# Scaling the values by sine on ScalarE instead of VectorE, in a linear-attention block with a mixture of experts

## The chip, the cores and the metric

The kernel runs on one core of a Trainium2 chip. The metric is the device time of one execution in microseconds (us); of several runs the median is taken. The engines of the core are TensorE (PE in the profile, its weight loads PEld), VectorE (DVE), ScalarE (ACT), GpSimd (POOL) and SyncE (SP), which here only issues transfers.

## The reference

One block on 2048 tokens of width 128, in float32: a causal linear attention with cosine weights, then a feed-forward layer of 8 experts of which each token takes the best two. Of the attention this is what matters:

```
Q, K, V = x@Wq + bq, x@Wk + bk, x@Wv + bv      # 16 heads of 64, x normalised
Qp, Kp = relu(Q), relu(K)
cosw, sinw = cos(angle(t)), sin(angle(t))
S_cos += (Kp*cosw) outer V ; S_sin += (Kp*sinw) outer V      # over the tokens, causal
z_cos += Kp*cosw           ; z_sin += Kp*sinw
num = (Qp*cosw) @ S_cos + (Qp*sinw) @ S_sin
den = max((Qp*cosw).z_cos + (Qp*sinw).z_sin, 1e-6)
out = (num / den) @ Wo + bo
```

The kernel puts the two weights on the values and not on the keys: it needs V*cosw and V*sinw for each token, and a column of cosw and one of sinw beside them for the denominators.

## The kernel before, in words

**Stages.** The 2048 tokens are taken in 4 supertiles i of 512 tokens, each of 4 chunks of 128. For each supertile there is a front, which makes the projections, and an attention, which goes over the chunks. The feed-forward layer (39 blocks of 128 places) follows. In the profile front 0 lies from about 9.7 to 32 us, front 1 from 70.7 to 94.5, front 2 from 135 to 158.7, front 3 from 199 to 223; the attention of each follows its front, and the experts run from about 270.

**A front on TensorE** (function `front` in the tensor block). Sixteen blocks j give keys (0 to 7) and queries (8 to 15), transposed, each in the bank j % 4 of PSUM, as three products of split operands (L1066, L1067, L1068). Eight value projections m, each one half of the heads of one chunk, all go into bank 4, also as three products. V_AT puts value projection m behind block 2m + 2, for m from 0 to 6. Then come the scores of the first head group pair (`scores`, L1134), the transposes of the first chunk's keys (`keys`, L1143), the last value projection, and in fronts 1 to 3 the ranks of the tokens before (`ranks`, L1247, L1250). A value projection waits for VectorE's addition of the one before (v_add), since they share a bank; block j waits until ScalarE has taken block j - 4 (big_ok). Pieces of the work of the supertile before are put between the blocks of fronts 1 to 3: output transposes (OT_AT = 3), output projection (WO_AT = 5), turning of the normalised rows (YT_AT = 11), gate (GATE_AT = 14).

**A front on ScalarE** (`front` in the scalar block). For each block it writes relu(block + bias) to SBUF (L580) in the order of j; in fronts 1 to 3 it takes the two halves of the turned outputs behind j = 3 (L565) and the turned rows behind j = 11 (L590); at the end it copies the turned keys of the first chunk (L572).

**A front on VectorE** (`values`, `front` in the vector block). For each projection m it adds the bias (L724) out of PSUM into `vb`, which has two slots, m % 2, and then scales it twice (L728): s = 0 by the cosine and s = 1 by the sine of the tokens, each a column with one number per partition, into `vcs`, the operand of the attention's products. `vb` lies in the same place as `os`, which the attention writes later. Between these stand: in front 0 the statistics of the other three supertiles, ahead of projections 4, 5 and 6 (`norm1_stats`, L683, L687, L690); in fronts 1 to 3 statistics, norm and the best two experts of the supertile before (`norm2_stats`, `norm2`, `normed2`, `best_two`, the last behind projection 6); ahead of projection 7 always the mask of the first scores (`masked`, L763). The second scores of TensorE wait for that mask (am_ok).

**GpSimd in the fronts.** After the last `norm1_stats` of front 0, and after `norm2` and `normed2` in the other fronts, it takes a reciprocal root (L430, L464), and then adds the output bias to a residual tile (`open_residual`, L452). `normalise` (L444) divides the attention's outputs of a chunk.

**The attention.** TensorE takes scores, the state's part (`before`, L1161) and the part within the chunk (`within`, L1182, L1189); ScalarE copies sums (`out_sums`, L608); VectorE adds to the state and takes the outputs (`taken`, L773, L779). A chunk's first products wait for both scaled halves of its values (v_rot).

Order in each engine's queue is the order of the code; an instruction that waits holds all behind it on its engine.

Of the kernel before, what the change touches and what calls it, by code (L numbers as in the profile page):

```python
# [20 lines left out]
ALU = mybir.AluOpType  # L21
ACT = mybir.ActivationFunctionType
# [8 lines left out]
H, DH = 16, 64  # L31
# [17 lines left out]
V_JOBS = 2 * SC  # L49
# [5 lines left out]


V_AT = {2 * _m + 2: _m for _m in range(V_JOBS - 1)}
KEYS_AT = {2: 1, 3: 2, 5: 3}
TURN_AT = {4: 0, 6: 1, 8: 2}

# [34 lines left out]
def key_bank(c, r):  # L95

    return 5 + 2 * r if c == 0 else 6 + r
# [15 lines left out]
def moe_block(nc, x, Wq, bq, Wk, bk, Wv, bv, Wo, bo, gate_w, w1, b1, w2, b2,  # L113
              c_rot, c_pair, c_ident, c_small, c_tri, c_ids, out, ybuf, zbuf):
    with ExitStack() as ctx:
        def sb(name, shape, dt=F32):
            return ctx.enter_context(nc.sbuf_tensor(name, shape, dt))

        def sem(name):
            return ctx.enter_context(nc.semaphore(name))  # L120
# [30 lines left out]
        cs4 = sb("cs4", [P, 4, SC])  # L151
# [48 lines left out]
        def sb_attn(name, shape, dt=F32):  # L200
            return attn.enter_context(nc.sbuf_tensor(name, shape, dt))
# [9 lines left out]
        vb = os[:].rearrange("p a r n -> p (a r n)")[:, 0:HD].rearrange("p (a n) -> p a n", a=2)  # L211
        vcs = sb_attn("vcs", [P, SC, H, 2, VW])
# [44 lines left out]
        v_ps = sem("v_ps")  # L257
        v_add = sem("v_add")
        v_rot = sem("v_rot")
        kn_ps = sem("kn_ps")  # L260
        kn_ok = sem("kn_ok")
        cs_ok = sem("cs_ok")
# [282 lines left out]
        def _(act):  # L545
# [15 lines left out]
            def turn_out(i, c):  # L561

                for half in range(2):
                    act.wait_ge(oT_ps, i * 2 * SC + 2 * c + half + 1)
                    act.activation(oT[:, c % 2, :, half * HT:half * HT + HT],  # L565
                                   ps[:, 6 + half, :].rearrange("p (a b) -> p a b", b=HT), ACT.Copy
                                   ).then_inc(oT_ok, 1)

            def keys(i, c):
                for r in range(2):  # L570
                    act.wait_ge(kn_ps, i * K_JOBS + 2 * c + r + 1)
                    act.activation(kn[:, c, :].rearrange("p (b r d) -> p b r d", r=2, d=DH)[:, :, r, :],  # L572
                                   ps[:, key_bank(c, r), :].rearrange("p (b d) -> p b d", d=DH), ACT.Copy).then_inc(kn_ok, 1)

            def front(i, tail):
                for j in range(QK_JOBS):
                    dst = (kT if j < NP else qT)[:, j % NP, :]
                    col = (NP if j < NP else 0) + j % NP
                    act.wait_ge(big_ps, i * QK_JOBS + j + 1)
                    act.activation(dst, ps[:, j % 4, :], ACT.Relu, bias=bcols[:, col:col + 1]).then_inc(big_ok, 1)  # L580
                    if tail and j == OT_AT:
                        turn_out(i - 1, SC - 1)
                    if tail and j == YT_AT:
                        y_turned(i - 1, 6)
                keys(i, 0)

            def y_turned(u, bank):
                n = len(UNITS[u][1]) * P
                act.wait_ge(yT_ps, u + 1)
                act.activation(yT[:, 0:n], ps[:, bank, 0:n], ACT.Copy).then_inc(yT_ok, 1)  # L590
# [10 lines left out]
            def out_sums(i, n):  # L601

                act.wait_ge(o_ps, i * GROUPS + n + 1)
                if n == 0:
                    act.wait_ge(v_rot, i * V_JOBS + V_JOBS)
                if n >= 2:
                    act.wait_ge(tcs_ok, i * GROUPS + n - 1)
                act.activation(os[:, n % 2, :, 0:CS], ps[:, 2 + 2 * (n % 2):4 + 2 * (n % 2), CS:2 * CS],  # L608
                               ACT.Copy).then_inc(os_ok, 1)

            def attention(i, tail):
                for n in range(GROUPS - 2):
                    c, g = n // NG, n % NG
                    if n % 2 == 0 and n // 2 + 1 in TURN_AT:
                        turn_out(i, TURN_AT[n // 2 + 1])
                    if n % 2 == 0 and n // 2 + 1 in KEYS_AT:
                        keys(i, KEYS_AT[n // 2 + 1])
                    out_sums(i, n)
# [10 lines left out]
            def last_pair(i):  # L629
                out_sums(i, GROUPS - 2)  # L630
                out_sums(i, GROUPS - 1)

            front(0, False)
            attention(0, False)
            for i in range(1, NS):
# [42 lines left out]
        def _(dve):  # L678
# [39 lines left out]
            def values(i, m, tail):  # L718
                dve.wait_ge(v_ps, i * V_JOBS + m + 1)
                if tail and m == 0:  # L720
                    dve.wait_ge(tcs_ok, i * GROUPS)
                if m >= 2:
                    dve.wait_ge(v_rot, i * V_JOBS + m - 1)
                dve.tensor_tensor(vb[:, m % 2, :], ps[:, 4, :], bv_all[:, (m % 2) * 512:(m % 2) * 512 + 512],  # L724
                                  ALU.add).then_inc(v_add, 1)
                dve.wait_ge(v_add, i * V_JOBS + m + 1)
                for s in range(2):
                    last = dve.tensor_scalar(vcs[:, m // 2, (m % 2) * 8:(m % 2) * 8 + 8, s, 0:DH],  # L728
                                             vb[:, m % 2, :].rearrange("p (h d) -> p h d", d=DH),
                                             cs4[:, s, m // 2:m // 2 + 1], None, ALU.mult)  # L730
                last.then_inc(v_rot, 1)

            def front(i, tail):
                angles(i)
# [327 lines left out]
        def _(pe):  # L1062
# [13 lines left out]
            def front(i, tail):  # L1076
# [3 lines left out]
                def block(j):  # L1080
                    if j >= 4:
                        pe.wait_ge(big_ok, i * QK_JOBS + j - 3)
                    if not tail and j == NP:
                        pe.wait_ge(whi_ok, 3)
                        pe.wait_ge(wlo_ok, 3)
                    w, b = 1 if j < NP else 0, j % NP
                    split3(ps[:, j % 4, :], (w_hi[w], w_lo[w]), (xT_hi, xT_lo),
                           lambda t: t[:, b * P:(b + 1) * P], lambda t: t[:]).then_inc(big_ps, 1)

                def values(m):  # L1090
                    if m >= 1:
                        pe.wait_ge(v_add, i * V_JOBS + m)
                    if not tail and m == 0:
                        pe.wait_ge(whi_ok, 2)
                        pe.wait_ge(wlo_ok, 2)
                    c, half = m // 2, m % 2
                    split3(ps[:, 4, :], (xT_hi, xT_lo), (w_hi[2], w_lo[2]),
                           lambda t: t[:, c * P:(c + 1) * P], lambda t: t[:, half * 512:half * 512 + 512]
                           ).then_inc(v_ps, 1)

                for j in range(QK_JOBS):
                    if tail and j == 2:
                        pe.wait_ge(tcs_ok, i * GROUPS)
                    block(j)
                    if j in V_AT:
                        values(V_AT[j])
                    if tail and j == OT_AT:
# [58 lines left out]
            def within(i, n, opening):  # L1166

                c, g = n // NG, n % NG
                pe.wait_ge(am_ok, i * PAIRS + n // 2 + 1)
                if opening and n == 1:  # L1170
                    pe.wait_ge(v_add, i * V_JOBS + V_JOBS)
                    pe.wait_ge(kn_ok, i * K_JOBS + 2)
                if opening and n >= 2:
                    pe.wait_ge(tcs_ok, i * GROUPS + n - 1)
                if g == 0:
                    pe.wait_ge(v_rot, i * V_JOBS + 2 * c + 2)
                    pe.wait_ge(kn_ok, i * K_JOBS + 2 * c + 2)
                    pe.wait_ge(vone, i + 1)
                for q in range(2):
                    for r in range(2):  # L1180
                        for t in (64, 0):
                            mm(ps[t:t + 64, 2 + 2 * (n % 2) + r, q * VW:q * VW + VW],  # L1182
                               am[:, n // 2 % 2, r, (2 * g + q) % (PH // 2), t:t + 64],
                               vcs[:, c, g * GH + 2 * r + q, 0, :],
                               start=(opening and q == 0), stop=True, skip_group_check=True)

                for q in range(2):
                    for r in (1, 0):
                        last = mm(ps[64 * r:64 * r + 64, 2 + 2 * (n % 2) + q, 2 * CS:3 * CS],  # L1189
                                  kn[:, c, (2 * g + q) * P + r * DH:(2 * g + q) * P + (r + 1) * DH],  # L1190
                                  vcs[:, c, g * GH + 2 * r + q, :, :].rearrange("p s v -> p (s v)"),
                                  start=True, stop=True, skip_group_check=True)
                last.then_inc(o_ps, 1)
# [83 lines left out]
            def attention(i, tail):  # L1277
                for p in range(1, PAIRS + 1):
                    if p < PAIRS:
                        scores(i, p)  # L1280
                    if p in KEYS_AT:
                        if p == 2 and tail:
# [5 lines left out]
                        if p == 5 and i == NS - 1:  # L1288
                            pe.wait_ge(match_ok, 1)
                            pe.wait_ge(x2_ok, i * SC + 1)  # L1290
                        keys(i, KEYS_AT[p])
                    if p in TURN_AT:
# [191 lines left out]
```

## Time and profile before

| what | before |
|---|---|
| median of 3 runs | 370.62 us (369.74 to 372.92) |
| the profiled execution | 369.52 us |
| its span, first to last instruction | 367.7 us |
| busy share TensorE, VectorE, ScalarE, GpSimd | 92%, 67%, 43%, 35% |
| mean granted clock of TensorE | 0.979 of full speed |

The profile is of one execution. Times in it are microseconds from the start of the span; "128x512 f32" is partitions x elements. A busy TensorE is not one at its peak, as its products overlap: what it loses is seen in the time from one start to the next. "idle before" and square brackets name what ended a wait.

### The profile page before, as it was taken

How to read it: one execution, taken by the hardware profiler on the slowest of the kernel's cores; microseconds unless marked ns; L12 is line 12 of the kernel's file. 1: busy time of each engine (PE TensorE's matmuls, PEld its weight loads, DVE VectorE, ACT ScalarE, POOL GpSimd, SP SyncE). 2: the span in 40 equal slices, each digit the busy share in tenths (PEclk: the TensorE clock that was granted, in tenths of full speed). 3: DMA queues.
4: the chain of work that ended last, by engine and by line, in shares of the span. 5: the costliest groups of instructions: out<-in, count | busy, mean ns of one | idle time of the engine just before them, and what ended most of it. 6: DMA issues, size and time to landing. Idle time of an engine off the chain costs nothing.

```text
span 367.7 us, 11502 instructions
## 1 busy us (share of the span) xinstructions
PE 339.4 (92%) x4381; PEld 307.6 (84%) x4381; DVE 244.9 (67%) x774; ACT 157.2 (43%) x369; POOL 129.9 (35%) x130
## 2 busy tenths in 40 slices
PE   8997999999999999999999999999999999999900
PEld 7766999887899988789998878888889999999900
DVE  4899764679966467996646798856756554555415
ACT  3753541455344145534414553322344555655500
POOL 4022522203077320307732030434138666455420
PEclk9999999999999999999999999999999999999965
DMA  7951530332001000000100007100556677775039
GB/s 257 305 223 51 224 137 4 153 144 107 9 27 41 18 9 3 0 11 26 44 18 9 1 2 208 40 28 27 149 156 191 188 206 225 200 214 178 35 100 243
DMA packets 32774, 38.68 MB, mean 105 GB/s; under 512 B 4139, under 2 KB 25024, under 8 KB 31696
## 3 DMA queue, kind: packets, MB, share of 16 engines
q1 hardware_dynamic: 27248, 31.90, 28.5%
q0 software_dynamic: 2272, 4.46, 3.4%
q10 hardware_dynamic: 3200, 1.58, 1.6%
q8 instruction: 36, 0.59, 0.7%
q14 instruction: 18, 0.15, 0.1%
HBM read 22.91 MB, written 15.47 MB: 104 GB/s over the span
## 4 chain that ended last, share of the span: by engine, by line
PE 78%; DVE 12%; issue 3%; DMA 3%; POOL 1%; ACT 1%; DVEq 0%; ACTq 0%; POOLq 0%
PE ps L1182 9%; PE ps L1365 8%; PE ps L1380 8%; PE ps L1134 8%; PE ps L1224 8%; PE ps L1161 7%; PE ps L1189 7%; PE ps L1066 5%; PE ps L1068 5%; PE ps L1067 5%; DMA zin<-zbuf 2%; DVE vcs L728 2%; PE ps L1214 2%; DVE am L763 2%; PE ps L1323 2%
## 5 line engine op out<-in xcount | busy, mean ns | idle before, releaser
L651 ACT ACTIVATE hT<-ps,b1t 128x128 f32<-128x128 f32 x156 | 44.5, 368 | 35.2 <-PE ps L1365 35.2
L486 POOL DMA_INDIRECT ybuf<-yr,slot x32 | 31.8, 994 | 67.8 <-DVE yr L858 28.6
L773 DVE TENSOR_TENSOR state<-ps,state 128x260 f32<-128x260 f32 x64 | 27.4, 428 | 42.3 <-ACT os L608 40.0
L608 ACT ACTIVATE os<-ps 128x260 f32<-128x260 f32 x64 | 24.8, 388 | 67.0 <-PE ps L1189 67.0
L444 POOL TENSOR_TENSOR on<-tcs,rden 128x1024 f32<-128x1024 f32 x16 | 30.4, 1901 | 64.7 <-DVE rden L786 64.7
L524 POOL DMA_INDIRECT zbuf<-z,tokens x39 | 37.9, 972 | 28.0 <-DVE z L1009 23.2
L1380 PE MATMUL ps<-w_sb,hT 128*128 x312 | 41.8, 277 | 0.6 <-DVE zs L1005 0.4
L1182 PE MATMUL ps<-vcs,am 128*64 128x65 f32 x1024 | 42.2, 225 | 0.0
L1365 PE MATMUL ps<-xb,w1b 128*128 128x128 f32 x312 | 41.8, 277 | 0.1
L1134 PE MATMUL ps<-qT,kT 64*128 64x128 f32 x512 | 37.2, 285 | 3.7 <-DVE am L763 3.7
L1182 PEld LDWEIGHTS ps<-vcs,am 128*64 128x64 f32 x1024 | 36.8, 137 | 3.9 <-issue 0.2
L1189 PE MATMUL ps<-vcs,kn 128*64 128x130 f32 x512 | 39.5, 275 | 0.0
L1134 PEld LDWEIGHTS ps<-qT,kT 64*128 64x128 f32 x512 | 31.2, 188 | 9.7 <-issue 8.7
L763 DVE TENSOR_TENSOR am<-ps,pair 128x1024 f32<-128x1024 f32 x32 | 38.6, 1206 | 0.8 <-PE ps L1134 0.8
L1380 PEld LDWEIGHTS ps<-w_sb,hT 128*128 128x128 f32 x312 | 37.9, 192 | 1.3 <-issue 1.1
L1365 PEld LDWEIGHTS ps<-xb,w1b 128*128 128x128 f32 x312 | 38.0, 192 | 0.6 <-issue 0.3
L1161 PE MATMUL ps<-state,qT 64*128 64x130 f32 x480 | 34.5, 279 | 0.9 <-DVE tcs L779 0.5
L728 DVE TENSOR_SCALAR vcs<-os,cs 128x512 f32<-128x512 f32 x64 | 32.6, 552 | 1.1
L1224 PE MATMUL ps<-wo_sb,oT 128*128 128x128 f32 x256 | 31.7, 279 | 0.0
L1224 PEld LDWEIGHTS ps<-wo_sb,oT 128*128 128x128 f32 x256 | 29.8, 192 | 1.9 <-issue 1.4
L1161 PEld LDWEIGHTS ps<-state,qT 64*128 64x128 f32 x480 | 29.9, 188 | 1.7 <-DVE tcs L779 1.7
L580 ACT ACTIVATE kT<-ps,bcols 128x512 f32<-128x512 f32 x32 | 21.6, 688 | 20.1 <-PE ps L1068 20.0
(121 smaller groups left out, 564.3 us busy)
## 6 DMA issues: line engine op xcount, KB each, us to landing
w1b<-in_L_ffn_w SPq DMA_DIRECT2D x39, 256.0 KB, 3.1
ybuf<-blank SPq DMA_DIRECT2D x8, 1152.0 KB, 4.8
yb<-ybuf SPq DMA_DIRECT2D x39, 72.0 KB, 2.8
w_sb<-in_L_ffn_w SPq DMA_DIRECT2D x8, 256.0 KB
x_sb<-in_L_attn_x SPq DMA_DIRECT2D x4, 256.0 KB, 5.5
pair<-c_pair SPq DMA_DIRECT2D x16, 64.0 KB, 2.0
zin<-zbuf SPq DMA_DIRECT2D x4, 256.0 KB, 5.5
zin<-zbuf ACTq DMA_DIRECT2D x4, 256.0 KB, 6.0
```

The costliest lines, as they stand in the source:

```text
L486: pool.indirect_dma_start(ybuf, bass.IndirectOffsetOnAxis(ap=slot[:, k, c:c + 1], axis=0), yr[:, k, c, :], None).then_inc(y_out[u], 16)
L524: pool.indirect_dma_start(zbuf, bass.IndirectOffsetOnAxis(ap=tokens[:, b:b + 1], axis=0), z[:, b % ZR, :], None, bounds_check=2 * T - 1, o ...
L651: act.activation(hT[:, b % 2, f, :], ps[:, b % 2 * 2 + f // 2, f % 2 * P:f % 2 * P + P], ACT.Gelu, bias=b1t[:, b % XR, f:f + 1]).then_inc( ...
L728: last = dve.tensor_scalar(vcs[:, m // 2, (m % 2) * 8:(m % 2) * 8 + 8, s, 0:DH], vb[:, m % 2, :].rearrange("p (h d) -> p h d", d=DH), cs4[ ...
L763: dve.tensor_tensor(am[:, p % 2, :, :, :], ps[:, 0:2, :].rearrange("p r (q t) -> p r q t", t=P), pair[:, c, None, None, :].broadcast_to([P ...
L1134: last = mm(ps[:, r, b * P:(b + 1) * P], kT[rows, of, c * P:(c + 1) * P], qT[rows, of, c * P:(c + 1) * P], start=True, stop=True)
L1161: mm(ps[:, 2 + 2 * (n % 2) + r, 0:2 * CS].rearrange("p (s b v) -> p b s v", s=2, b=2)[:, q, :, :], qT[rows, 2 * g + q, c * P:(c + 1) * P], ...
L1182: mm(ps[t:t + 64, 2 + 2 * (n % 2) + r, q * VW:q * VW + VW], am[:, n // 2 % 2, r, (2 * g + q) % (PH // 2), t:t + 64], vcs[:, c, g * GH + 2 ...
L1189: last = mm(ps[64 * r:64 * r + 64, 2 + 2 * (n % 2) + q, 2 * CS:3 * CS], kn[:, c, (2 * g + q) * P + r * DH:(2 * g + q) * P + (r + 1) * DH], ...
L1224: last = mm(ps[:, 7, at:at + D], oT[:, c % 2, pr, :], wo_sb[:, pr, :], start=(pr == 0), stop=(pr == NP - 1))
L1365: last = mm(ps[:, b % 2 * 2 + f // 2, f % 2 * P:f % 2 * P + P], w1b[b % WR][:, f * P:(f + 1) * P], xb[:, b % XR, :], start=True, stop=True ...
L1380: last = mm(ps[:, z_bank(b), 0:D], hT[:, b % 2, f, :], w, start=(f == 0), stop=(f == FB - 1))
```

## The change

ScalarE gets a function `values_sine`, which waits for the addition of projection m and scales `vb` by the sine into `vcs`. In `front` it stands behind the relu of block 2m + 3 for m from 0 to 6, that is one block behind the projection's own place, and for m = 7 behind the key copies. VectorE's `values` keeps the addition and the cosine. A new semaphore v_sin counts ScalarE's scalings; whoever waited for v_rot now waits for both.

```diff
 V_AT = {2 * _m + 2: _m for _m in range(V_JOBS - 1)}
+SINE_AT = {_j + 1: _m for _j, _m in V_AT.items()}
...
+            def values_sine(i, m):
+
+                act.wait_ge(v_add, i * V_JOBS + m + 1)
+                act.activation(vcs[:, m // 2, (m % 2) * 8:(m % 2) * 8 + 8, 1, 0:DH],
+                               vb[:, m % 2, :].rearrange("p (h d) -> p h d", d=DH), ACT.Copy,
+                               scale=cs4[:, 1, m // 2:m // 2 + 1]).then_inc(v_sin, 1)
...
                     act.activation(dst, ps[:, j % 4, :], ACT.Relu, bias=bcols[:, col:col + 1]).then_inc(big_ok, 1)
+                    if j in SINE_AT:
+                        values_sine(i, SINE_AT[j])
                     if tail and j == OT_AT:
                         turn_out(i - 1, SC - 1)
                     if tail and j == YT_AT:
                         y_turned(i - 1, 6)
                 keys(i, 0)
+                values_sine(i, V_JOBS - 1)
...
                 if n == 0:
                     act.wait_ge(v_rot, i * V_JOBS + V_JOBS)
+                    act.wait_ge(v_sin, i * V_JOBS + V_JOBS)
...
                 if m >= 2:
                     dve.wait_ge(v_rot, i * V_JOBS + m - 1)
+                    dve.wait_ge(v_sin, i * V_JOBS + m - 1)
...
                 dve.wait_ge(v_add, i * V_JOBS + m + 1)
-                for s in range(2):
-                    last = dve.tensor_scalar(vcs[:, m // 2, (m % 2) * 8:(m % 2) * 8 + 8, s, 0:DH],
-                                             vb[:, m % 2, :].rearrange("p (h d) -> p h d", d=DH),
-                                             cs4[:, s, m // 2:m // 2 + 1], None, ALU.mult)
-                last.then_inc(v_rot, 1)
+                dve.tensor_scalar(vcs[:, m // 2, (m % 2) * 8:(m % 2) * 8 + 8, 0, 0:DH],
+                                  vb[:, m % 2, :].rearrange("p (h d) -> p h d", d=DH),
+                                  cs4[:, 0, m // 2:m // 2 + 1], None, ALU.mult).then_inc(v_rot, 1)
...
                 if g == 0:
                     pe.wait_ge(v_rot, i * V_JOBS + 2 * c + 2)
+                    pe.wait_ge(v_sin, i * V_JOBS + 2 * c + 2)
```

## Rows read from the trace of the kernel before

**Rows 1.** The page: busy us, share of the span and instructions of each engine.

```profile
PE 339.4 (92%) x4381; PEld 307.6 (84%) x4381; DVE 244.9 (67%) x774; ACT 157.2 (43%) x369; POOL 129.9 (35%) x130
```

**Rows 2.** TensorE's waits: engine, line and releaser, us in total, times, longest.

```profile
PE ps L1134 <- DVE am L763: 3.7, 5, 2.0
...
PEld ps L1066 <- DVE os L724: 2.6, 6, 1.0
```

**Rows 3.** The chain that ended last, fronts 0 and 1: start, us, what.

```profile
19.32 0.70 DVE os L724
20.05 0.88 DVE vcs L728 x2
...
28.07 0.70 DVE os L724
29.20 1.58 DVE vcs L728
...
32.06 1.16 PE ps L1134 x16
...
89.60 0.70 DVE os L724
```

**Rows 4.** All instructions of line 728: minimum, median and maximum in ns.

```profile
L728 DVE TENSOR_SCALAR vcs<-os,cs x64: 474/486/1581, 13.6 to 223.8; 128x512 f32<-128x512 f32 x64
```

**Rows 5.** End of front 0: line 728's pair (as rows 4), then timelines of GpSimd and VectorE.

```profile
L728 DVE TENSOR_SCALAR vcs<-os,cs x2: 487/1034/1581, 28.8 to 29.2; 128x512 f32<-128x512 f32 x2
...
28.24 1.08 POOL L430 TENSOR_TENSOR rstd<-veps,neg_half 128x4 f32<-128x4 f32 x1 [1.84 <-DVE veps L690]
29.22 1.28 POOL L452 TENSOR_TENSOR x_sb<-x_sb,bo_all 128x512 f32<-128x512 f32 x1
...
30.70 1.21 DVE L763 TENSOR_TENSOR am<-ps,pair 128x1024 f32<-128x1024 f32 x1
```

**Rows 6.** Timeline of TensorE in front 0.

```profile
22.98 0.50 PE L1066 MATMUL ps<-W,xT_hi 128*128 128x512 f32 x1 [0.22 <-DVE os L724]
...
24.95 0.40 PE L1068 MATMUL ps<-xT_hi,W 128*128 128x512 f32 x1
25.90 0.50 PE L1066 MATMUL ps<-W,xT_hi 128*128 128x512 f32 x1 [0.56 <-DVE os L724]
...
27.48 1.16 PE L1134 MATMUL ps<-qT,kT 64*128 64x128 f32 x16
...
29.39 0.39 PE L1067 MATMUL ps<-W,xT_hi 128*128 128x512 f32 x1
...
29.62 0.40 PE L1068 MATMUL ps<-W,xT_lo 128*128 128x512 f32 x1
```

**Rows 7.** Timeline of TensorE at the end of front 1.

```profile
93.48 0.59 PE L1250 MATMUL ps<-any,tri 128*128 128x32 f32 x4
...
94.45 1.16 PE L1134 MATMUL ps<-qT,kT 64*128 64x128 f32 x16 [0.38 <-DVE am L763]
```

**Rows 8.** ScalarE: groups by shape (busy us, mean ns | idle before), then timelines of fronts 0 and 1.

```profile
L580 ACT ACTIVATE qT<-ps,bcols 128x512 f32<-128x512 f32 x32 | 22.0, 689 | 15.8 <-PE ps L1068 15.4
L572 ACT ACTIVATE kn<-ps 128x512 f32<-128x512 f32 x32 | 17.4, 595 | 20.3 <-PE ps L1143 20.3
L553 ACT ACTIVATE W<-kn 128x1024 fp32r<-128x1024 f32 x3 | 3.2, 1055 | 3.2 <-DMA kn<-in_L_attn_Wk 2.1 <-DMA kn<-in_L_attn_Wq 1.1
...
11.89 3.02 ACT L580 ACTIVATE kT<-ps,bcols 128x512 f32<-128x512 f32 x5
...
74.50 0.69 ACT L580 ACTIVATE kT<-ps,bcols 128x512 f32<-128x512 f32 x1 [0.70 <-PE ps L1068]
```

**Rows 9.** Timeline at the start of front 1: GpSimd and VectorE beside each other.

```profile
70.92 1.91 POOL L444 TENSOR_TENSOR on<-tcs,rden 128x1024 f32<-128x1024 f32 x1 [10.30 <-DVE rden L786]
71.02 0.29 DVE L791 TENSOR_TENSOR x_sb<-ps,x_sb 128x128 f32<-128x128 f32 x1 [0.17 <-PE ps L1224]
...
71.22 1.63 DVE L962 COPY cnt<-small 128x8 f32<-128x8 f32 x1
```

More of the change, by code:

```diff
@@ L259, in moe_block @@
         v_rot = sem("v_rot")
+        v_sin = sem("v_sin")
         kn_ps = sem("kn_ps")
```

## Prediction, made before the changed kernel was run

> **What bounds the kernel now.** I read the page first. TensorE is busy 92% of the span, VectorE 67%, ScalarE 43% [rows 1]. So ScalarE has room and VectorE is not the bound on average; but the change lies in four short stretches, the fronts, where the projections are made, and only these count. Second, the waits of TensorE: it stands still for VectorE in two places that concern us, the score products of L1134 behind the mask (L763), 3.7 us in 5 times, and the value projections behind the bias addition (L724), 2.6 us in 6 times [rows 2]. Third, the chain that ended last. In front 0 it leaves TensorE at 19.32 and stays on VectorE until TensorE comes back at 32.06: additions of 0.70, pairs of scalings of 0.88, statistics, and at the end one scaling of 1.58 before the mask [rows 3]. In front 1 the chain goes over to VectorE only at 89.60 and is back at 94.45 [rows 3, 7]; fronts 2 and 3 repeat front 1, so one pattern is shown. Everywhere else the chain of the fronts and of the attention behind them is TensorE's. So VectorE's second scaling is on the path in front 0 four times (projections 3 to 6) and in each later front once, with some of it hidden.
>
> **What the change removes.** Half of L728: 32 of 64 scalings leave VectorE. One takes 0.486 us at the median [rows 4], but two back to back take 0.88, so the second adds 0.40 to VectorE's row. In front 0 the pairs behind projections 3, 4 and 5 each give back 0.40: 1.20. The pair behind projection 6 is special: it lasts from 28.80 to 30.78, since the second one, the sine, starts at 29.20, just as GpSimd's residual opening (L452) begins its 1.28 from 29.22, and lasts 1.58 [rows 3, 5]. The first, the cosine, ran beside GpSimd's L430 with 0.487 and was not held. In the new order only the cosine stands there. GpSimd's two instructions are released by VectorE's variance just ahead of that addition, so they move with it, and the cosine keeps its place before L452. The mask then comes 30.70 - 29.20 = 1.50 earlier on VectorE's row [rows 5]. Front 0: 1.20 + 1.50 = 2.70.
>
> What is late next in front 0? The mask needs the first scores, which run from 27.48 for 1.16 [rows 6]. They move up by the stalls of TensorE ahead of them: 24.95 to 25.90 less the 0.23 that such products keep (29.39 to 29.62) is 0.72 lost, 0.16 more than the bracket of that row has, and the stall at 22.98 with its 0.22 loses 0.38 by the same measure, together 1.10; what stays of them with a VectorE period 0.40 shorter is about 0.2, so the scores end near 27.7 and the mask starts at 30.70 - 2.70 = 28.00. VectorE is still the later one, by 0.3. TensorE's last value projection (L1068 at 29.62) moves up alike and ends before 29.2; the second scores then start at 32.06 - 2.70 = 29.36. The cap, if VectorE cost nothing, is all of TensorE's idle time: 0.38 + 0.72 + (32.06 - 29.62 - 0.23) = 3.3. The attention behind has no TensorE wait of this size, so the gain is kept.
>
> In fronts 1 to 3 the scaling behind projection 6 stands ahead of the search for the best two experts, of the mask and of the second scores. VectorE gets there 0.40 earlier. TensorE has ended its ranks at 93.48 + 0.59 = 94.07 [rows 7] and starts the scores at 94.45: 0.38 to gain, of which the change from one kind of product to another keeps some. Bounds 0.08 and 0.38; I take 0.30, three times: 0.90. The other scalings of these fronts lie beside TensorE's projections, and removing them there gives nothing.
>
> **What it adds.** 32 ScalarE instructions, 128x512 from SBUF with a scale per partition, written in pieces of 64. The trace has no such one. Nearest rows: a copy of 128x512 out of PSUM 0.595, a relu of the same size with a per-partition bias 0.689, a copy of 128x1024 from SBUF 1.055 [rows 8]. I take 0.69, as the relu also has a per-partition operand; bounds 0.60 and 1.06. Started back to back they come closer: five relus take 3.02, (3.02 - 0.69) / 4 = 0.58 apart. A pair of relus and one scaling is then 1.8 us of ScalarE (2.2 at the upper bound) for each two key or query blocks and one value projection of TensorE, nine products at 0.23 = 2.1 us. ScalarE keeps up, and even at 2.2 it falls back 0.1 a pair, 0.7 in a front, while a block's bank is wanted again only four blocks later.
>
> The Trainium skill ("ScalarE: Activation LUTs", Rules for kernel authors) would keep such multiplications on VectorE, and its section What ACT_TABLE_LOAD costs gives, for 512 elements and one pointer operand, 186 + 93 + 427 = 706 ns by its figures, an estimate; the rows show the same price against 0.49 on VectorE, and the sum would be the same by it, as the extra time lies where ScalarE otherwise idles.
>
> The waits: each scaling on ScalarE stands behind the relu of the block after its projection and waits for the addition. Behind it queue the later relus, in fronts 1 to 3 also two copies of attention outputs (behind the first) and the turned rows (behind the fifth), at the end the two key copies (behind the seventh) and the sums of the first group (behind the eighth). A projection ends one block (three products, 0.7) before that relu's block does, and the addition lasts 0.70, so it is over when the relu starts, as at 74.50 in front 1 [rows 8], and a relu later the scaling finds it done; nothing is held unless VectorE itself is late. The key copies: addition 6 ends at 28.07 + 0.69 - 1.20 = 27.56, the scaling at about 28.3, two copies at 29.5; the products that read them come behind the second scores, 29.36 + 1.1 = 30.5. The eighth scaling ends near 30.6, the first sums are asked for only after the next products, near 31.5. VectorE's addition m now also waits for scaling m - 2 on ScalarE, which is over a microsecond done. I put all waits at 0, with 0 to 0.3 for their issue.
>
> **Sum.** 2.70 + 0.90 = 3.6 us. The profiled execution took 369.52, its span is 367.7 with 1.8 around it; it would become 365.9. The median of the runs is 370.62, 1.1 above; there I forecast 367.0. The forecast's own range: 3.3 + 3 x 0.38 = 4.4 at most (366.2), 2.2 + 3 x 0.08 = 2.4 at least if half a microsecond in front 0 goes to waits (368.2).
>
> **Rivals.** (a) GpSimd holds the mask instead. In front 0 the mask now runs from 28.00 beside L452, where the sine stood. If it is held like that one, 1.58 - 0.48 = 1.1 is given back: gain 2.5, 368.1. For it: L452 blocked the sine, and a copy of 128x8 (L962) beside GpSimd's L444 took 1.63. Against it: the residual addition L791, which reads PSUM and SBUF as the mask does, ran beside the same L444 from 71.02 in 0.29 [rows 9]. The Trainium skill ("SBUF — State Buffer", SBUF: two separate sides) names as the locked ones VectorE's instructions in a 2-port mode or with two SBUF inputs; by that rule the mask, with one input in PSUM, is not held, and rows 9 agree.
>
> (b) The time is saved in front 0 and given back in the attention behind it, by something there that does not move, such as a transfer: then only 0.9 is left, 369.7. Against it: TensorE's waits behind front 0 are small and name VectorE, no DMA.
>
> (c) Slower: ScalarE paces the fronts, because the strided scaling from SBUF is far dearer than a relu. In front 0 its row starts at 11.89; sixteen relus at 0.60 and six scalings must be done by 32.06: (32.06 - 11.89 - 9.6) / 6 = 1.76 us for a scaling is where it decides. In front 1, from 74.50, thirteen relus, two copies and the turned rows (9.6 in all) leave (94.45 - 74.50 - 9.6) / 6 = 1.73. At twice the price of the 128x1024 copy, 2.1, the second scores wait 6 x 0.35 = 2.1 longer than before in each front: 4 x 2.1 = 8.4, 379.0. Nothing in the rows comes near that.
>
> **Chances.** Forecast 0.78, (a) 0.09, (b) 0.08, (c) 0.05. A measurement of this kernel tells about 1%, 3.7 us, from no change; the forecast of 3.6 lies on that line, so I split it 0.40 to 0.38. Faster by over 1% 0.40, within 1% 0.38 + 0.09 + 0.08 = 0.55, slower 0.05. The range reaches over (b) up to 369.9 and, for the spread of the runs below their median (0.9), down to 365.4; (c) is left out.
>
> **What would show it.** In the profile after: 32 scalings on VectorE, none above 0.6 in front 0; ScalarE's at 0.60 to 0.75; the mask of front 0 at 28.0 with 1.2 us, the second scores at 29.4, those of front 1 at about 91.4 (94.45 - 2.7 - 0.3). A held cosine in fronts 1 to 3 may stay, at no cost, as TensorE has projections beside it. I am wrong if the first mask starts late or lasts over 2 us, if TensorE waits for relus (big_ok), or if the second scores of front 0 come before 28.8.

## The result and the profile after

The changed kernel takes 364.62 us at the median of six runs (364.33 to 364.90). Six runs of the kernel before beside it have 371.03 (369.05 to 372.92), so the ratio of the means is 0.984, with a 95% interval from 0.981 to 0.986. The forecast was 367.0 with a range down to 365.4: the change gains about 6 us where 3.6 were forecast. The profiled execution of the changed kernel took 364.69, with a span of 362.9; that of before 369.52 and 367.7, so these two differ by 4.8.

The page, engine line (columns as in [rows 1]):

```profile
PE 338.2 (93%) x4381; PEld 307.9 (85%) x4381; DVE 231.9 (64%) x742; ACT 175.3 (48%) x401; POOL 129.9 (36%) x130
```

VectorE has 32 instructions fewer and ScalarE 32 more, as the diff says. By line, the two halves of what was L728 [rows 4] are now these (minimum, median and maximum in ns):

```profile
L580 ACT ACTIVATE vcs<-os,cs x32: 717/722/742, 14.2 to 218.9; 128x512 f32<-128x512 f32 x32
...
L741 DVE TENSOR_SCALAR vcs<-os,cs x32: 486/488/1578, 13.6 to 218.9; 128x512 f32<-128x512 f32 x32
```

The waits (engine, line and releaser, us in total, times, longest), against [rows 2]:

```profile
ACT vcs L580 <- DVE os L738: 2.6, 4, 0.7
...
PEld ps L1078 <- DVE os L738: 0.9, 2, 0.6
...
PE ps L1146 <- DVE am L775: 0.7, 2, 0.5
```

The score products waited 3.7 us for the mask, now 0.7; the weight loads of the value projections waited 2.6 for the bias addition, now 0.9. ScalarE waits for additions too, four times, and no row names a wait of another engine for L580.

The chain in front 0, against [rows 3] (start, us, what):

```profile
19.09 0.70 DVE os L738
19.82 0.49 DVE vcs L741
...
26.75 0.70 DVE os L738
27.48 0.33 DVE vcs L741
27.88 1.23 DVE am L775
29.24 1.16 PE ps L1146 x16
```

Each pair of 0.88 has become one scaling of 0.49, the held scaling of 1.58 is gone from the path, and the chain is back on TensorE at 29.24 and not at 32.06. What stands at the end of the front now, against [rows 5] (timeline of ScalarE, VectorE, GpSimd and TensorE):

```profile
27.48 0.73 ACT L580 ACTIVATE vcs<-os,cs 128x512 f32<-128x512 f32 x1
27.48 0.49 DVE L741 TENSOR_SCALAR vcs<-os,cs 128x512 f32<-128x512 f32 x1
...
27.87 1.28 POOL L454 TENSOR_TENSOR x_sb<-x_sb,bo_all 128x512 f32<-128x512 f32 x1
27.88 1.22 DVE L775 TENSOR_TENSOR am<-ps,pair 128x1024 f32<-128x1024 f32 x1
...
28.22 1.09 ACT L574 ACTIVATE kn<-ps 128x512 f32<-128x512 f32 x2
...
29.24 1.16 PE L1146 MATMUL ps<-qT,kT 64*128 64x128 f32 x16 [0.16 <-DVE am L775]
...
30.33 0.69 PE L1195 MATMUL ps<-vcs,am 128*64 128x65 f32 x16
```

The mask now stands beside GpSimd's addition: the two start within 0.01 us, and the mask takes its usual 1.22.

In the later fronts the second scores come at 91.06, 154.71 and 218.40, 0.57, 0.58 and 0.54 sooner after those of the front before than without the change (62.39, 64.23 and 64.23 apart there). Where that comes from is seen in TensorE's timeline of front 2, first before:

```profile
149.30 0.40 PE L1068 MATMUL ps<-xT_hi,W 128*128 128x512 f32 x1
149.63 0.66 PE L1230 MATMUL ps<-ident,yr 128*128 128x128 f32 x4
...
157.73 0.59 PE L1250 MATMUL ps<-any,tri 128*128 128x32 f32 x4
158.68 1.16 PE L1134 MATMUL ps<-qT,kT 64*128 64x128 f32 x16 [0.36 <-DVE am L763]
```

and after:

```profile
145.91 0.39 PE L1080 MATMUL ps<-xT_hi,W 128*128 128x512 f32 x1
146.14 0.60 PE L1243 MATMUL ps<-ident,yr 128*128 128x128 f32 x4
...
154.15 0.59 PE L1263 MATMUL ps<-any,tri 128*128 128x32 f32 x4
154.71 1.16 PE L1146 MATMUL ps<-qT,kT 64*128 64x128 f32 x16
```

From the ranks to the scores it was 0.95, it is 0.56: 0.39. From the projection to the turned rows (L1230, L1243) it was 0.33, it is 0.23: 0.10, and from them to the next product 0.41 and 0.36: 0.05 more. Their weight loads waited 1.1 us for VectorE's rows (L820), in three times, one in each of these fronts; no such wait is left. The rest, 0.04, is spread over the front in steps of 0.01. So the two profiled executions are accounted for by 2.82 in front 0, 0.57 + 0.58 + 0.54 = 1.7 in the others, and 0.3 behind them, in the experts and the end, which I followed no further. That leaves the other half of the surprise: the medians differ by 6.0 to 6.4, the profiled executions by 4.8.

### The profile page after: what moved, and what is told of

Same layout as the page of the kernel before. It is cut to its first block, busy times and chain, and to the rows that moved or that the text cites. A ratio compares the mean times of both kernels' runs of the same rounds, so it can differ in the third digit from the quotient of the medians.

```text
span 362.9 us, 11502 instructions
## 1 busy us (share of the span) xinstructions
PE 338.2 (93%) x4381; PEld 307.9 (85%) x4381; DVE 231.9 (64%) x742; ACT 175.3 (48%) x401; POOL 129.9 (36%) x130
## 3 DMA queue, kind: packets, MB, share of 16 engines
q10 hardware_dynamic: 3200, 1.58, 1.6%
## 4 chain that ended last, share of the span: by engine, by line
PE 83%; DVE 8%; DMA 3%; issue 2%; ACT 1%; POOL 1%; ACTq 0%; DVEq 0%; POOLq 0%
PE ps L1146 9%; PE ps L1195 9%; PE ps L1393 9%; PE ps L1378 8%; PE ps L1237 8%; PE ps L1173 7%; PE ps L1202 7%; PE ps L1078 6%; PE ps L1080 5%; PE ps L1079 5%; DMA zin<-zbuf 2%; PE ps L1155 2%; PE ps L1227 2%; PE ps L1336 2%; PE ps L1365 1%
## 5 line engine op out<-in xcount | busy, mean ns | idle before, releaser
L738 DVE TENSOR_TENSOR os<-ps,bv_all 128x512 f32<-128x512 f32 x32 | 22.1, 690 | 12.9 <-PE ps L1080 12.9
```

## The experiments

The kernel before ran again with each group of kernels: 369.15 to 371.28, median 370.56 (23 runs) beside e1 to e4; 369.01 to 373.27, median 370.69 (35), beside e5, e6, e7 and e9; 369.03 to 373.69, median 369.81 (17), beside e8 and e10 to e12; each group ran on a chip of its own. The time given for a run is its median, the ratio that of the means. "Distance" is the time in the profile from the first projection of front 0 to its second scores: 22.30 before, 19.49 after (29.24 - 9.75).

**The kernel before, unchanged (e1).**

> The kernel before, unchanged, timed against itself. If the part of the gain that the two traces do not show (4.8 us between the profiled executions, 6.4 between the medians) comes from executions of the kernel before that lose time, its runs spread over 2 us or more again and their spans differ by as much; the ratio is 1.00. If the spread was only that of the first chip, all runs lie within 1 us and the gain of the other kernels of this call is near 4.8.

369.58 us (369.13 to 372.75, 12 runs), ratio 0.999 [0.997, 1.001]. So the same program, run beside itself, differs by 1.0 at the median (369.58 and 370.56). Its profiled execution took 370.65, that is 1.1 longer than that of before, with the same stall at the end of front 0. TensorE's timeline behind that stall:

```profile
31.50 1.16 PE L1134 MATMUL ps<-qT,kT 64*128 64x128 f32 x16 [2.02 <-DVE am L763]
32.59 1.08 PE L1182 MATMUL ps<-vcs,am 128*64 128x65 f32 x16
33.45 1.08 PE L1189 MATMUL ps<-vcs,kn 128*64 128x130 f32 x8
34.32 1.08 PE L1182 MATMUL ps<-vcs,am 128*64 128x65 f32 x16
35.19 1.07 PE L1189 MATMUL ps<-vcs,kn 128*64 128x130 f32 x8
36.18 0.49 PE L1134 MATMUL ps<-qT,kT 64*128 64x128 f32 x4
```

and the same products in the profile of before:

```profile
33.16 0.69 PE L1182 MATMUL ps<-vcs,am 128*64 128x65 f32 x16
...
35.13 0.72 PE L1134 MATMUL ps<-qT,kT 64*128 64x128 f32 x8
```

Four groups of products take 3.59 (32.59 to 36.18) in the one and 1.97 (33.16 to 35.13) in the other: 1.62 lost. (The spans differ by 1.1 only, as the first projection started 0.58 sooner here, at 9.18.) The windows say why. Of this kernel (stretch, its us, busy time of PE, PEld, DVE, ACT and POOL, then the granted clock, DMA share, GB/s):

```profile
32.00:33.00 1.00, 1.00 (x20) 0.88 (x19) 1.00 (x3) 0.00 (x0) 0.00 (x0) 0.85 0.00 0
33.00:34.00 1.00, 1.00 (x20) 1.00 (x18) 1.00 (x1) 0.00 (x0) 0.00 (x0) 0.50 0.00 0
34.00:35.00 1.00, 1.00 (x20) 1.00 (x18) 0.00 (x1) 0.39 (x1) 0.00 (x0) 0.50 0.00 1
...
36.00:37.00 1.00, 1.00 (x18) 0.82 (x16) 0.28 (x1) 0.69 (x2) 0.00 (x0) 0.95 0.99 415
```

and of the kernel before, as first profiled:

```profile
33.00:34.00 1.00, 1.00 (x27) 0.88 (x25) 1.00 (x3) 0.00 (x0) 0.00 (x0) 1.00 0.00 0
```

About a microsecond after the stall of 2.02 us ended, the granted clock falls to 0.50, the lower of its two levels (1.2 GHz), though TensorE is busy again; it is on its way back in the stretch from 36 to 37. The Trainium skill ("TensorE: Matmul & The Clock Gate", What's actually happening) describes a gate that passes half of the pulses after a lull in TensorE's work; the 0.50 agrees, and that the same program does it in one execution and not in the next is what these two profiles show. The mean clock of each execution sorts the times: of the 75 runs of the kernel before, 37 have 0.975 or less, with a median of 370.92, and 38 have 0.978 or more, with a median of 369.63. Three of the twelve runs of e1 are of the first kind too. The first profile of before (0.979) was of the second kind.

**Sine on ScalarE in front 0 alone (e2), and in fronts 1 to 3 alone (e3).** A function says where; elsewhere VectorE keeps both scalings.

```diff
+def on_act(i, m):
+    return i == 0          # e2_front0; i > 0 in e3_fronts123
...
-                for s in range(2):
+                for s in range(1 if on_act(i, m) else 2):
```

> The sine goes to ScalarE in front 0 only. By my theory of the steps the second scores of front 0 start at 29.2 (32.06 before) and those of front 1 at 91.6 (94.45 less 2.8); span 364.9, gain 2.8 against a profiled execution like that of before. If the spread of the kernel before comes from front 0, the runs of this kernel lie within 1 us of each other and the median gain is over 4; if it comes from the later fronts or from elsewhere, they spread over 2 us as before.

366.38 us (366.19 to 366.63, 6 runs), ratio 0.990 [0.988, 0.992]. The distance is 19.50, as with the whole change. The second scores of front 1 come 62.39 behind those of front 0, exactly as before: nothing of front 0's gain is given back.

> The sine goes to ScalarE in fronts 1 to 3 only. By the trace after, each of these fronts gives back 0.56 (0.39 at the second scores, 0.1 at the turned rows, the rest at two value projections), so 1.7 in all: second scores of front 1 at 93.9, span 366.0. By the prediction's step it would be 0.3 each, 0.9 in all. If the spread of the kernel before comes from front 0, it stays here.

368.85 us (367.40 to 371.24, 12 runs), ratio 0.997 [0.995, 0.999]. The distance stays, and with it a stall of 2.03; the later fronts are shorter by 0.59, 0.58 and 0.54. Seven of the twelve runs have a mean clock of 0.977 or less (median 369.19), five 0.979 or more (367.99). So the lost clock stays where the stall of front 0 stays.

**Only projection 6 (e4), and all but projection 6 (e5).** `on_act` returns `m == 6` and `m != 6`.

> Only the sine of projection 6 goes to ScalarE, in all four fronts. By my theory front 0 keeps 1.5 of its 2.8 (the scaling held by GpSimd) and each later front about 0.4 (the scaling ahead of the best two experts and the mask): 2.7 in all, span 365.0. The rival, that it is VectorE's load in general that counts and not this place, gives an eighth of the whole for each front, 0.6 in all.

366.75 us (366.22 to 367.65, 6 runs), ratio 0.991 [0.989, 0.993]. The distance is 20.82, 1.48 shorter, where 1.50 stood in the sum for the held sine; the stall is down to 0.52. Each later front gives 0.37 to 0.39.

> All sines but those of projection 6 go to ScalarE. By my theory of the steps front 0 gains 1.3 (0.12 at projection 2, 0.4 behind each of 3, 4 and 5) and each later front the 0.17 that is not at the second scores: 1.8 in all, and the scaling held by GpSimd stays. TensorE then still stands 1.7 us ahead of the second scores of front 0 (2.04 before). If such a stall lets the clock drop in some executions, the runs still spread over 2 us or more and the median gain is near 1.8; if the drop needs the longer stall, they lie within 1 us and the median gain is above 2.5.

368.49 us (366.94 to 371.00, 12 runs), ratio 0.994 [0.992, 0.997]. The distance is 20.98, 1.32 shorter, where 3 x 0.40 = 1.20 stood for the pairs. Fronts 2 and 3 give 0.19 and 0.18. Four runs have a clock of 0.975 or less, and the profiled execution is one of them (TensorE's timeline):

```profile
31.04 1.46 PE L1164 MATMUL ps<-qT,kT 64*128 64x128 f32 x16 [1.65 <-DVE am L793]
32.42 1.13 PE L1214 MATMUL ps<-vcs,am 128*64 128x65 f32 x16
```

A stall of 1.65 is followed by the same slow products, 1.13 for 0.69, and the second scores of front 1 come 63.81 behind those of front 0, where 62.39 - 0.18 = 62.21 was due: 1.60 lost, as in e1.

**Another way to the held sine (e6).** The kernel before, with GpSimd's residual opening put behind its first normalisation, so that it doesn't meet the sine:

```diff
-                        open_residual(i)
                     if i >= 1:
                         rows_paced(i, c)
                     normalise(i, c)
+                    if c == 0:
+                        open_residual(i)
```

> The kernel before, with GpSimd's opening of the residual moved behind the first normalisation, so that it is no longer beside the scaling of projection 6. No sine is moved. By my theory the held scaling falls from 1.58 to 0.49, the stall of TensorE at the second scores of front 0 from 2.0 to 0.95, and the profiled execution gains 1.1; if the clock drops only behind the long stall, the runs lie within 1 us and the median gain is about 2.4. If the spread has another cause, the gain is 1.1 and the spread stays.

368.47 us (368.01 to 370.28, 12 runs), ratio 0.996 [0.994, 0.998]; the distance is 21.21, which is 1.09 shorter, the stall 0.94, and no run has a clock below 0.978. The pair of scalings behind projection 6 lasts 0.88, as the others do. So the hold is GpSimd's, and all of its 1.1 can be had without ScalarE. The runs still spread over 2.3 us and not 1: the slowest, 370.28, has a clock of 0.982 and lost its time in some other way.

**Filling the stall.** The kernel before, with eight useless products of 128x128 into a free bank behind the last value projection of front 0 (e9); in e11 also one and three of them at the two smaller stalls.

```diff
                 if tail:
                     ranks(i - 1)
+                else:
+                    for _ in range(8):
+                        mm(ps[:, 6, 0:P], state[:, 0, 0:P], state[:, 1, 0:P], start=True, stop=True)
```

> The kernel before, with eight products of no use (128x128, some 0.23 us each) that TensorE makes at the end of front 0, where it would stand still for 2.0 us. Nothing else moves, so the second scores come at the same time behind the mask. By my theory, that it is the clock that some executions of the kernel before lose behind this stall, the granted clock stays at its upper level, all runs lie within 1 us of each other near the fastest of before (369.2), and the median gains 1.0 to 1.5. By the rival, that the spread comes from transfers or from VectorE and GpSimd, the runs spread as before and the median is the same.

369.42 us (369.03 to 371.36, 12 runs), ratio 0.998 [0.995, 1.001]. TensorE's timeline:

```profile
29.49 1.95 PE L1124 MATMUL ps<-state 128*128 128x128 f32 x16
31.69 1.16 PE L1137 MATMUL ps<-qT,kT 64*128 64x128 f32 x16 [0.25 <-DVE am L763]
```

Each of the eight is two rows of the profile. The second scores come no sooner (distance 22.33), but no run has a clock below 0.978. Ten lie within 369.03 to 369.82; two, at 371.30 and 371.36, ran at 0.982 and 0.980, so the clock isn't what they lost.

> The kernel before with products of no use in all three stalls of front 0: eight at its end, and one and three where VectorE's addition holds the value projections (0.4 and 0.7 us). If the two slow executions of twelve that were left with the eight products alone come from a clock that falls behind the smaller stalls, all runs now lie within 1 us near 369.3; if some are again 2 us above, their cause lies elsewhere and stays open.

369.58 us (368.94 to 370.06, 12 runs), ratio 0.997 [0.995, 1.000]; all within 1.1 us, none below 0.979, distance 22.33. What e9 and e11 show is the clock: it is low in none of their 24 runs, and in 24 of the 52 of the kernel before beside them. Their medians are those of the kernel before in the executions that keep the clock (369.63); in time, the ratios of 0.998 and 0.997 are hardly clear of 1.

**How dear may the scaling be?** The changed kernel, with each of ScalarE's scalings done twice (e7) or three times (e8), each repetition behind the one ahead of it:

```diff
+                for k in range(2):
+                    last = act.activation(vcs[:, m // 2, (m % 2) * 8:(m % 2) * 8 + 8, 1, 0:DH],
...
+                    if k < 1:
+                        last.then_inc(v_more, 1)
+                        act.wait_ge(v_more, (i * V_JOBS + m) * 1 + k + 1)
+                last.then_inc(v_sin, 1)
```

> The changed kernel, with every scaling on ScalarE made twice, one behind the other: about 1.5 us where it was 0.72. By the prediction's account of ScalarE as the pace maker (its point of decision was about 1.75), front 0's last relu ends near 30.3 and the second scores there come 1.1 later than in the changed kernel; fronts 1 to 3 have room and lose nothing: 1.1 slower than the changed kernel in all, still faster than before. If ScalarE had no room at all, 32 x 0.75 = 24 slower.

368.32 us (367.50 to 369.56, 10 runs), ratio 0.995 [0.993, 0.997] to the kernel before, and by the spans (366.5 and 362.9) 3.6 dearer than the changed kernel, 0.4 of it by a later start (first projection at 10.19). Its second scores of front 0 come at 30.01, 0.3 later by the distance, and behind them stands a new wait (TensorE's timeline):

```profile
32.43 0.69 PE L1201 MATMUL ps<-vcs,am 128*64 128x65 f32 x16 [1.26 <-ACT kn L575]
```

That is the key copies, queued on ScalarE behind the seventh scaling. Each later front loses about 0.5 more. So this expectation failed: 1.1 later second scores and nothing else were expected, and the loss is 0.3 there, 1.3 behind them and 0.5 in each later front.

> The changed kernel, with every scaling on ScalarE made three times, about 2.3 us. This is above the 1.75 at which the prediction's slower case decides: by it the second scores would wait 6 x 0.55 = 3.3 longer than in the kernel before in each front, 13 us slower than the kernel before, some 383. If the relus' banks and the additions that wait for ScalarE hold TensorE already earlier, it is more than that; if ScalarE's order has more slack than I gave it, less than 5.

390.12 us (389.69 to 390.45, 4 runs), ratio 1.052 [1.047, 1.057]. The waits are spread over all that ScalarE serves:

```profile
DVE os L744 <- ACT vcs L582: 12.7, 11, 2.1
...
PE ps L1256 <- ACT yT L608: 4.6, 3, 1.5
...
PE ps L1243 <- ACT oT L568: 2.9, 3, 1.0
PE ps L1152 <- ACT qT L595: 2.3, 2, 1.5
```

and its windows show the clock too:

```profile
32.00:70.00 38.00, 35.10 (x619) 32.45 (x617) 21.40 (x42) 18.44 (x36) 8.82 (x7) 0.91 0.25 101
...
100.00:140.00 40.00, 40.00 (x711) 37.19 (x712) 25.91 (x68) 20.07 (x40) 16.92 (x15) 0.96 0.07 22
...
160.00:210.00 50.00, 48.38 (x776) 43.38 (x774) 32.75 (x81) 29.29 (x54) 19.37 (x19) 0.97 0.07 19
```

Behind the stalled fronts, 38 x 0.09 + 40 x 0.04 + 50 x 0.03 = 6.5 us of full clock are lost; in each of these stretches the kernel before has 1.00. From 210 to 285, with 0.97 and 0.98, come about 1.8 more. The second scores of front 0 come 25.15 behind the first projection, 2.85 later than in the kernel before, and the products behind them wait 2.15 for the key copies.

**Is there more in front 0?** In e10 the changed kernel, with the statistics of the last supertile moved from front 0 into its attention (behind the second pair of scores):

```diff
-                    if not tail and 4 <= m < NS + 3:
+                    if not tail and 4 <= m < NS + 2:
...
+                    if not tail and p == 1:
+                        norm1_stats(NS - 1)
```

> The changed kernel, with the statistics of the last supertile (L696, L700, L703, 1.4 us of VectorE) moved out of front 0, behind the first two sums of its attention. By the chain of waits of the changed kernel VectorE still holds TensorE there, 0.55 between 28.69 and 29.24 less 0.23, and a stall of 0.35 at 24.94; without the last statistics the mask comes about 1.0 earlier, or when the first scores allow it, near 27.7. I expect 0.3 less than the changed kernel; if the statistics then hold the sums behind them, nothing or up to 0.5 lost.

364.89 us (364.54 to 365.67, 6 runs), ratio 0.985 [0.981, 0.988]. The distance is 19.47: nothing gained, though VectorE has 1.4 less to do ahead of the mask. It stands idle there instead: 0.54 until the last projection but one is made and 0.68 until the first scores are, so the mask starts as late as with the change alone. The second scores wait for no mask here (28.68 behind a projection at 28.15, 0.53; with the change alone 0.55). The third scores wait 0.29 for theirs, and the second scores of front 1 come 62.20 behind those of front 0, 0.38 later than with the change alone (61.82).

In e12 the changed kernel as it is:

> The changed kernel again, on the chip of these runs: 364.6, all runs within 1 us, ratio 0.983; TensorE's granted clock at its upper level from 28 to 40 us.

364.82 us (363.82 to 366.84, 7 runs), ratio 0.983 [0.979, 0.987]: the result again, and no better or worse than e10. The profiled execution is the 366.84, which lost its time elsewhere (TensorE's timeline):

```profile
6.78 0.28 PE L1341 MATMUL ps<-ident,brows 16*128 16x16 f32 x1 [0.78 <-DMA ident<-c_ident]
...
11.76 0.47 PE L1078 MATMUL ps<-xT_hi,W 128*128 128x512 f32 x1
```

A constant that landed late made TensorE wait 0.78 at the start, and the first projection came at 11.76 and not at 9.75. The other 1.2 lies in slower products behind that wait: the four of L1085 take 1.06 for 0.60 and the twelve of L1336 that follow 2.29 for 1.50, though the row of the granted clock shows 1.00 there; their cause stays open. From its first projection to its second scores it takes 19.48, as the change did. That such starts also made the two late runs of e9 and the slowest of the kernel before is likely, but only argued.

**What the experiments say together.** For each: the gain that its trace shows (in front 0 and three later fronts), the gain of the lowest run and of the median over those of the kernel before beside it, the stall left at the second scores of front 0, and the runs at a mean clock of 0.977 or less.

| | trace | lowest | median | stall | low clock |
|---|---|---|---|---|---|
| whole change, first runs | 2.8 + 1.7 = 4.5 | 4.7 | 6.4 | 0.16 | 0 of 6 |
| front 0 alone (e2) | 2.8 | 3.0 | 4.2 | 0.19 | 0 of 6 |
| projection 6 alone (e4) | 1.5 + 1.1 = 2.6 | 2.9 | 3.8 | 0.52 | 0 of 6 |
| residual later (e6) | 1.1 | 1.0 | 2.2 | 0.94 | 0 of 12 |
| all but 6 (e5) | 1.3 + 0.5 = 1.8 | 2.1 | 2.2 | 1.65 | 4 of 12 |
| fronts 1 to 3 alone (e3) | 1.7 | 1.8 | 1.7 | 2.03 | 7 of 12 |
| eight products (e9) | 0 | 0.0 | 1.3 | 0.25 | 0 of 12 |
| more products (e11) | 0 | 0.1 | 0.2 | 0.24 | 0 of 12 |
| whole change again (e12) | 2.8 + 1.7 = 4.5 | 5.2 | 5.0 | 0.16 | 0 of 7 |

The gain of the lowest runs is that of the trace within 0.3, but for the last row (0.7). The medians of the first four gain 1.1 to 1.9 more than the trace shows, those that keep a long stall at most 0.4 more; such a median by itself can be off by 1.0, as e1 shows. How much the median gains by the clock depends on how many of the runs beside it had lost it: 7 of 17 beside e11, where it is 0.2, and beside e12, where it is 5.0 and not 6.4; 17 of 35 beside e9.

## Why the prediction was right and wrong

**Front 0 was right.** Forecast 2.70 with the second scores at 29.36; measured 2.82 and 29.24. Both terms have their own run: the pairs 1.20, measured 1.32 (e5), as a small stall behind projection 2 gave 0.12 that the sum left out; the held sine 1.50, measured 1.48 (e4). The mask started at 27.88 for a forecast 28.00. That the mask would be the last to arrive held by a narrow margin, a wait of 0.16, and e10 shows the floor: without VectorE's last statistics the mask waits for the first scores, and nothing more comes.

**Fronts 1 to 3 were mis-sized:** 0.30 each, measured 0.57. Of the 0.38 ahead of the second scores I let the change to another kind of product keep some; it keeps nothing, as the scores start 0.56 behind ranks that last 0.59, and 0.39 is gained. And "the other scalings of these fronts give nothing" was wrong: they give 0.18 (e5), most of it at the turned rows, whose weight loads waited for VectorE in each of these fronts, 1.1 in all. I had counted only the waits at L1134 and L1066. Together 0.8 us.

**What failed outright is the step from the profiled execution to the median.** I carried the 1.1 us by which the median lay above it over to the changed kernel as if it were a constant. It is not one: in half of the executions of the kernel before (37 of 75, by their mean clock) TensorE's clock fell to 0.50 behind the very stall that the change removes, at 1.3 us by the two medians and 1.6 by the two profiles that show it (e1, e5). The clock of the three runs that I had is not on record, and the 3.4 by which one of them lay above the profiled execution is more than the clock costs; late starts as in e12 may be in it. The execution that I read kept its clock, so neither this price nor its cause could be seen in its trace; that the runs lay 0.2, 1.1 and 3.4 above it was the hint. 365.9 for a new profiled execution plus nothing would have been the consistent forecast, and with 0.1 more from front 0, 0.8 from the later fronts and 0.3 from the end that is the 364.7 measured.

**ScalarE's price and waits.** 0.69 forecast, 0.722 measured, inside the bounds. Its four waits for an addition (2.6 in all) are those of the eighth scaling, one in each front, and hold nothing up. The key copies end at 29.31 (forecast 29.5) and are read at 30.33. In front 0 ScalarE still stands idle for 0.22 of each 2.09 that two blocks and a value projection take, and the one new wait of TensorE that names it is 0.4 of a weight load that stood for 0.36 before.

**Rival (a), the mask held, is refuted:** 1.22 beside GpSimd's 1.28. The Trainium skill ("SBUF — State Buffer", SBUF: two separate sides) counts VectorE's instructions with two SBUF inputs among the locked ones; the mask has one of its inputs in PSUM, and this row agrees. The cosines that do meet GpSimd in the later fronts still last up to 1.578, at no cost: VectorE's next addition waits for TensorE all the same (0.19 in front 1). **Rival (b), given back in the attention, is refuted** by the 62.39 of e2. **Rival (c) didn't happen at 0.72, but I left two things out of it.** For the second scores its point holds: at three scalings, 2.2, it gives 6 x (2.2 - 1.76) = 2.6 in front 0, and e8 shows 2.85. But ScalarE's key copies are due sooner, at 30.33 in the changed kernel, where the products behind the scores start: (30.33 - 11.89 - 9.6 - 1.1) / 7 = 1.1 us a scaling. At two, 1.46, e7 waits there, though it stays below the kernel before. And at three the new stalls cost the clock in the attention behind them, 6.5 us and more, so that the kernel is 20 slower than before, where 13 were expected for e8 by the waits alone.

## What to carry to other kernels

Work is best moved off an engine where its instruction is the last to arrive, even to one where it takes longer, if that one has room: here 0.72 us on ScalarE replaced 0.40 to 1.50 on VectorE's path. At 1.46 much of the gain was gone, as work queued behind it on ScalarE came late, and at 2.2 the kernel was slower than before. Where one profiled execution lies below the runs, ask what the others lose before adding the difference as a constant: sort the runs by their mean granted clock, and look for a stall that such a loss could follow. A stall of TensorE of about two microseconds then has two prices, its own length and, in some executions, slow products behind it.

## What was not expected of the hardware

The same stall, 2.02 to 2.04 us long, is followed by a granted clock of 0.50 in one execution and of 1.00 in another (the two profiles above). It was followed by it after 1.65 us as well, while no run of the kernels whose stall in front 0 was 0.94 us or shorter (61 in the table, 6 of e10), nor of e7, which waits 1.26 behind the scores (10), shows the lower mean clock. Eight useless products in the gap were enough to keep it. What decides between two executions of one program was not settled.
